# Turned norm in other banks, the key projection in three pieces, and an inverse deviation by a GpSimd power

## The chip, the cores and the metric

The kernel runs on one core of one Trainium2 chip. The metric is the device time of one execution in microseconds, the median of several runs; lower is better. TensorE multiplies (PE; its weight loads are PEld), VectorE is DVE, ScalarE is ACT, GpSimd is POOL, SyncE is SP and only issues DMAs.

## The reference

Four images of 256 channels and 32 x 32 points pass a convolution-attention block, a multi-head attention and a mixture of experts. Cut to what matters here:

```python
n = h * w                                     # 1024 points an image
k = conv1x1(xA, wk, bk).reshape(b, IC, n)     # IC = 128
v = conv1x1(xA, wv, bv).reshape(b, IC, n)
q = conv1x1(xA, wq, bq).reshape(b, IC, n)
attn = softmax(einsum('bcn,bcm->bnm', v, q), axis=2)
av = einsum('bcn,bnm->bcm', k, attn)
avw = (einsum('oc,bcn->bon', wwg, av) - bn1_m) * scale1 + bn1_b
o = (conv1x1(avw, wout, bout) - bn2_m) * scale2 + bn2_b
x = relu(o + xA)
t = to_tokens(x)                              # (4, 1024, 256)
t = t + attention(_ln_t(t), w_qkv, w_out, b_out)    # 8 heads
t = t + experts(_ln_t(t))                           # 8 experts, 2 for each token
out = from_tokens(t)

def _ln_t(v, eps=1e-05):
    m = mean(v, axis=-1); s = var(v, axis=-1)
    return (v - m) / sqrt(s + eps)
```

## The kernel before, in words

The kernel is written engine by engine: each engine has its own list of instructions, and semaphores order them. It has three parts: the convolution part (to about 290 us of the span), the heads' attention, and the experts. The change lies in the first part, which runs four times, once for each image (`tokens(b, last)` on TensorE at L1098, ScalarE at L843, VectorE at L1620 and SyncE at L444). Such a run is called a block here. The part also prepares the experts' weights: ScalarE scales each of 32 weight parts and rounds it to 16 bits (`split_weights`, L840 and L841), GpSimd subtracts to get the low half (L666) and then issues the load of the part after next (L649). Eight parts belong to each block.

A block on TensorE, in order:

1. `scores` (8 tiles of 128 points, three 16-bit products each for high and low halves) and `weigh` (L1122, with the exponentials of ScalarE), over a ring of three banks of PSUM (`PP[0]` to `PP[2]`; two banks in the fourth block). Each `PP` is 128 x 1024 in f32. The weighted sum gathers in `PP[3]`.
2. The output product of two halves into `PP[0]` and `PP[1]`, as soon as VectorE has made `y1` from `PP[3]` (L1656).
3. `project_q(b + 1, 0)`: the first half of the next block's q projection, into `PP[0]` (L1039).
4. The tokens turned by products with an identity that also holds the router's weights (L1154), into `PP[1]`, `PP[3]` and `PP[2]` (`TURNED`). VectorE takes their statistics (L1669, L1598, L1600) and ScalarE copies them out (L864, L865).
5. `project_q(b + 1, 1)`, `project_v(b + 1)` into `PP[1]`, `project_k(b + 1)` into `PP[2]` (L1064: eight blocks of 128 points, two f32 products each, which the profile shows as 32 records of L1023).
6. A wait for the low halves of q and v, which VectorE makes (L1531, L1536), since the next step overwrites their banks.
7. The normed tokens turned: 8 transposes into `PP[0]` and 8 into `PP[1]` (L1173). ScalarE copies each bank as the high half (L880), VectorE makes the low half (L1700).
8. The queries and keys of the heads (`u` of 0 to 3, L1194, banks `PP[2]`, `PP[3]`, `PP[0]`, `PP[1]` through `qk_bank`), evicted by ScalarE as high half (L890) and by VectorE as low half (L1709), and stored. The buffer has two places, so `u` = 2 waits until the store of `u` = 0 has landed.
9. The heads' values into `PP[2]` and `PP[3]` (L1205), evicted by ScalarE (L896) and VectorE (L1718). The next block's first scores wait for all four low halves.

Between 4 and 7 lies the normalisation. VectorE adds epsilon to the variance (L1600), ScalarE takes the square root (L868), VectorE the reciprocal (L1681), and then eight tensor-scalar operations subtract the mean and multiply, from SBUF to SBUF (L1689). ScalarE's order there is: the tokens' copies, the square root, `keep_q` (L827), `keep_v` (L831), `split_weights(b, 5)`, the copies of the turned norm. VectorE's order is: normalisations, two small sums for the router (L1691, L1693), low half of q, low half of v, `keep_k` (L1610: adds the bias to all keys), low halves of the turned norm, the residual's bias (L1703), low halves of the queries.

In the fourth block (`last`) there is no next image: its q, v and k steps are left out, TensorE also turns and multiplies the router's weights (`router_turned`, `router_weights`), and `split_weights(b, 5)` comes behind that.

GpSimd goes through the 32 parts in order, and has a hand-written inverse root for the later norms (`tail_rstd`, L715).

## Time and profile before

| | us |
|---|---|
| median of 3 runs | 1182.17 |
| lowest and highest run | 1179.77, 1188.64 |
| profiled execution, span from first to last instruction | 1183.2 |
| PE busy | 1105.0 (93%) |
| DVE busy | 818.8 (69%) |
| ACT busy | 628.7 (53%) |
| POOL busy | 600.2 (51%) |

The profile gives the span of the execution it was taken from; that execution's device time is not listed apart. A row of a timeline has the start in us from the start of the span, the duration in us, engine, line, operation, what is written from what, shapes, a count where equal rows are merged, and in brackets the time that the engine stood idle before it with what ended the idle time. A row of the chain has start, duration and what the end of the program waited for just then.

### The profile page before, as it was taken

The numbers are of one execution on the slowest core, as the hardware profiler recorded it, in microseconds if no ns is written. First come the engines' busy times: TensorE is split into PE (matmuls) and PEld (weight loads), VectorE is DVE, ScalarE is ACT, GpSimd is POOL, SyncE is SP. The second block draws the span as 40 slices with busy tenths as digits, with TensorE's granted clock in tenths as the row PEclk, the third lists the DMA queues.
The fourth block names the chain that finished last, engine by engine and source line by source line (L and its number), as shares of the span: only waits on it lengthen the run. The fifth ranks groups of instructions, "written<-read, shape, count | busy, mean of one in ns | idle before, by whom it ended". The sixth has DMA issues, their size and how long they took to land.

```text
span 1183.2 us, 28483 instructions
## 1 busy us (share of the span) xinstructions
PE 1105.0 (93%) x10344; PEld 728.7 (62%) x10344; DVE 818.8 (69%) x1493; ACT 628.7 (53%) x1144; POOL 600.2 (51%) x513
## 2 busy tenths in 40 slices
PE   7999999978999999999999989898999999999995
PEld 4454645434444454555445545687899988989883
DVE  4666566766788788788878892768555656655773
ACT  3566676546677666766775665453333333333332
POOL 3424242314888763775477546167545445544540
PEclk9999999989999999999999999999999999999999
DMA  5356842626123230433243213723333233323328
GB/s 173 89 181 211 311 160 94 184 69 196 51 56 87 82 82 29 104 100 98 68 115 91 60 43 100 303 38 77 53 54 54 43 52 55 46 46 47 46 38 289
DMA packets 98884, 120.60 MB, mean 102 GB/s; under 512 B 29024, under 2 KB 76064, under 8 KB 98112
## 3 DMA queue, kind: packets, MB, share of 16 engines
q1 hardware_dynamic: 75280, 70.40, 20.3%
q0 software_dynamic: 20400, 42.08, 15.9%
q10 hardware_dynamic: 3072, 6.30, 1.5%
q8 instruction: 89, 1.46, 0.5%
q14 instruction: 43, 0.35, 0.1%
HBM read 73.10 MB, written 45.47 MB: 100 GB/s over the span
## 4 chain that ended last, share of the span: by engine, by line
PE 70%; DVE 11%; issue 6%; DMA 6%; ACT 3%; DVEq 3%; POOL 1%; SPq 1%; ACTq 0%; POOLq 0%
PE PP L1023 21%; PE PP L1448 11%; PE PP L1307 9%; PE PP L1333 8%; PE PP L1122 3%; DVE mxp L1739 3%; PE PP L1254 3%; PE PP L1194 3%; PE PP L1039 3%; PE PP L1322 2%; PE PP L1317 2%; DMA res_d<-WORK,lb 2%; PE PP L1154 1%; DVEq L2016 1%; DVE WORK L2017 1%
## 5 line engine op out<-in xcount | busy, mean ns | idle before, releaser
L953 ACT ACTIVATE WB<-PP 128x512 f32<-128x512 f32 x512 | 268.6, 606 | 146.1 <-PE PP L1333 146.0
L1739 DVE TENSOR_REDUCE mxp<-PP 128x2 f32<-128x1024 f32 x242 | 287.0, 1219 | 62.3 <-PE PP L1254 62.0
L993 ACT ACTIVATE WORK<-PP,b1c 128x256 f32<-128x256 f32 (+1 forms) x320 | 139.4, 450 | 239.4 <-PE PP L1023 191.7
L699 POOL TENSOR_TENSOR WB<-WB 128x1024 f32<-128x1024 f32 x84 | 197.8, 2358 | 89.4 <-PE PP L1322 58.7
L782 POOL DMA_INDIRECT res_d<-WORK,lb x70 | 117.6, 1680 | 157.8 <-DVE WORK L2034 144.7
L1448 PE MATMUL PP<-WB,WORK 128*128 x1704 | 193.8, 274 | 0.0
L1023 PE MATMUL PP<-WORK,WB 128*128 128x256 f16 (+1 forms) x1552 | 175.9, 273 | 2.4 <-DVE WORK L2003 1.7
L1448 PEld LDWEIGHTS PP<-WB,WORK 128*128 128x128 f16 x1704 | 165.2, 98 | 19.6
L1023 PE MATMUL PP<-WORK 128*128 128x128 f16 (+6 forms) x1086 | 161.1, 300 | 11.3 <-DVE WORK L1656 3.6
L1023 PEld LDWEIGHTS PP<-WORK,WB 128*128 (+1 forms) x1552 | 152.2, 102 | 22.2 <-issue 4.8
L1333 PE MATMUL PP<-WORK 97*128 97x256 f16 x1024 | 158.0, 277 | 6.7 <-ACT WB L953 4.2
L666 POOL TENSOR_TENSOR WB<-WORK,WB 128x1024 f16<-128x1024 f32 x32 | 68.8, 2151 | 168.4 <-ACT WORK L841 168.3
L1023 PEld LDWEIGHTS PP<-WORK 128*128 128x128 f16 (+1 forms) x1086 | 100.5, 118 | 73.2 <-issue 22.6
L1307 PE MATMUL PP<-WB,WORK 128*32 128x256 f32 x2048 | 139.4, 390 | 2.9 <-ACT WB L939 1.6
L1333 PEld LDWEIGHTS PP<-WORK 97*128 97x128 f16 x1024 | 84.1, 98 | 80.2 <-ACT WB L953 46.1
L2017 DVE TENSOR_TENSOR WORK<-WORK 128x512 f16<-128x512 f32 (+1 forms) x160 | 101.6, 635 | 13.0 <-issue 1.3
L742 POOL DMA_INDIRECT list_d<-meta,idx x64 | 62.6, 978 | 59.3 <-issue 15.6
L2028 DVE SCALAR_TENSOR_TENSOR WORK<-PP,WORK 128x512 f32<-128x512 f32 (+1 forms) x40 | 25.2, 631 | 97.0 <-PE PP L1448 84.2
L772 POOL DMA_INDIRECT WORK<-rows_d,lb x70 | 71.7, 1025 | 37.9 <-issue 35.5
L1307 PEld LDWEIGHTS PP<-WB,WORK 128*32 128x32 f32 x2048 | 56.1, 110 | 52.6 <-issue 31.7
L2015 DVE CAST WORK<-WORK 128x512 f16<-128x512 f32 (+1 forms) x160 | 65.3, 408 | 21.1 <-ACT WORK L993 16.6
L1254 PE MATMUL PP<-WB 32*128 32x512 f16 x484 | 48.4, 387 | 10.9 <-DVE mxp L1739 5.9
(319 smaller groups left out, 1205.1 us busy)
## 6 DMA issues: line engine op xcount, KB each, us to landing
WORK<-in_L_ffn_W_dram POOLq DMA_DIRECT2D x32, 512.0 KB, 4.3
res_d<-WORK SPq DMA_DIRECT2D x8, 1024.0 KB, 5.2
late_d<-WB POOLq DMA_DIRECT2D x1, 6144.0 KB, 19.3
WB<-late_d ACTq DMA_DIRECT2D x3, 2048.0 KB, 14.0
v_d<-WORK SPq DMA_DIRECT2D x4, 1024.0 KB, 5.2
WORK<-q_hi_d SPq DMA_DIRECT2D x16, 256.0 KB, 3.7
WORK<-v_d SPq DMA_DIRECT2D x8, 512.0 KB, 5.6
WORK<-k_hi_d SPq DMA_DIRECT2D x16, 256.0 KB, 3.9
```

The costliest lines, as they stand in the source:

```text
L699: pool.tensor_tensor(PS[n % 2], PR[n % 3][:, 0], PR[n % 3][:, 1], ALU.add).then_inc(s("pair_kept"), 1)
L772: pool.indirect_dma_start(xs[t % 2][:, a].rearrange("p s c -> p (s c)"), None, rows_d[0:(B if t >= EARLY else B - 1) * N, :], bass.Indirec ...
L782: pool.indirect_dma_start(res1_d[:, :], bass.IndirectOffsetOnAxis(ap=lb[:, t % LISTS, a, 1:2], axis=0), ysb[u][:, a], None, compute_op=ALU ...
L953: act.activation(PR[n % 3][:, c // 2, c % 2 * 2:c % 2 * 2 + 2], SCORES[m % 3] .rearrange("p (h n) -> p h n", h=2), ACT.Exp).then_inc(s("e_ ...
L993: act.activation(hid[:, k, 0:width], hidden_bank(k)[:, 0:width], ACT.Gelu, bias=b1c[:, bass.ds(e, 1), k], scale=1.0 / WSCALE)\
L1023: mm = pe.matmul(dst, lhsT, rhs, start=(n == 0), stop=(n == len(pairs) - 1))
L1254: mm = pe.matmul(PP[2 + h // 2][:, h % 2 * HALF:(h % 2 + 1) * HALF], QM[rows_at, g, at:at + P], KM[rows_at, g, k * HALF:(k + 1) * HALF], s ...
L1307: pe.matmul(WEIGHED[h * D:(h + 1) * D, 0:QN], VV[par][:, 2 * s4 + i, h * D:(h + 1) * D], PR[n % 3][:, i, h], start=(s4 + i == 0), stop=(s4 ...
L1333: mm = pe.matmul(SCORES[m % 3][:, i * QN:(i + 1) * QN], KP[g][0:QK_ROWS + 1, h, j * P:(j + 1) * P], QP[0:QK_ROWS + 1, g, h, q:q + QN], sta ...
L1448: mm = pe.matmul(PP[2][:, u * HALF + a * C:u * HALF + (a + 1) * C], lhsT, rhs, start=(n == 0), stop=(n == len(pairs) - 1))
L1739: dve.tensor_reduce(mxp[:, n // 4 % 2, i, h:h + 2, k], PP[2 + h // 2][:, :].rearrange("p (h n) -> p h n", h=2), X_AXIS, ALU.max).then_inc( ...
L2017: dve.tensor_tensor(hs[u][:, 1, k, 0:width], hid[:, k, 0:width], hs[u][:, 0, k, 0:width], ALU.subtract).then_inc(s("hs_kept"), 1)
```

## The change

The diff, cut to its core. The turned norm goes to `PP[3]` and `PP[0]` in the first three blocks, the queries and keys to `PP[1]`, `PP[3]`, `PP[2]`, `PP[0]`, the values to `PP[1]` and `PP[3]`. The key projection is cut into blocks 0 and 1 (ahead of the output product), 2 to 4 (behind the values' projection) and 5 to 7 (behind the transposes), evicted by VectorE in two parts. GpSimd makes the inverse deviation with one `pow` after its part 4 of each block. ScalarE's split of part 5 moves between `keep_q` and `keep_v`. TensorE's waits for the evictions of the turned norm now stand at the products that need them, whose order changes. VectorE's two small sums and the second part of the keys move behind the low halves of the turned norm.

```diff
+K_FIRST, K_NORM = 2, 5
         def qk_bank(u, last):
-            return PP[(2, 3, 2, 0)[u]] if last else PP[(u + 2) % 4]
+            return PP[(2, 3, 2, 0)[u]] if last else PP[(1, 3, 2, 0)[u]]
+        def turned_norm_bank(c, last):
+            return PP[c] if last else PP[(3, 0)[c]]
+        def value_bank(part, last):
+            return PP[2 + part] if last else PP[(1, 3)[part]]
...
+            pool.memset(half8[:, :], -0.5)
...
+            def inverse_deviation(b):
+                pool.wait_ge(s("stat_kept"), b + 1)
+                pool.tensor_tensor(small[:, 3], small[:, 1], half8[:, :], ALU.pow).then_inc(s("sd_kept"), 1)
...
                 if i + 2 < len(parts):
                     load_part(i + 2)
+                if i % 8 == 4:
+                    inverse_deviation(i // 8)
...
-                act.wait_ge(s("stat_kept"), b + 1)
-                act.activation(small[:, 2], small[:, 1], ACT.Sqrt).then_inc(s("sd_kept"), 1)
                 if not last:
                     keep_q(b + 1)
+                    split_weights(b, 5)
                     keep_v(b + 1)
...
-                else:
-                    split_weights(b, 5)
...
-                    act.activation(lnT[:, c, 0], PP[c][:, :], ACT.Copy).then_inc(s("lnT_kept_a"), 1)
+                    act.activation(lnT[:, c, 0], turned_norm_bank(c, last)[:, :], ACT.Copy)\
+                       .then_inc(s("lnT_kept_a"), 1)
...
-            def project_k(n):
-                if n:
+            def project_k(n, blocks):
+                if n and blocks[0] == K_FIRST:
                     pe.wait_ge(s("tk_kept_a"), 3 * n)
-                for t in range(NT):
+                for t in blocks:
...
-                            "k_made" if t == NT - 1 else None)
+                            "k_made" if t in (K_FIRST - 1, NT - 1) else None)
...
+                    elif i == 1:
+                        pe.wait_ge(s("vt_kept_a"), FREE + b)
                     elif i == 2 and not last:
-                        pe.wait_ge(s("k_kept"), b + 1)
-                        pe.wait_ge(s("vt_kept_a"), FREE + b)
+                        pe.wait_ge(s("k_kept"), 2 * (b + 1))
...
+                if not last:
+                    pe.wait_ge(s(f"ld_{'xy'[(b + 1) % 2]}0"), (b + 1) // 2 * 16 + 16)
+                    pe.wait_ge(s(f"ld_{'xy'[(b + 1) % 2]}1"), (b + 1) // 2 * 16 + 16)
+                    project_k(b + 1, range(K_FIRST))
                 for c in range(CC):
                     for h in range(2):
                         pe.wait_ge(s("y1_kept"), b * 2 + (h + 1))
...
+                        if g == 2 and c == 0 and not last:
+                            pe.wait_ge(s("k_kept"), 2 * (b + 1) + 1)
...
                     project_v(b + 1)
-                    project_k(b + 1)
-                    pe.wait_ge(s("q_low"), b + 2)
-                    pe.wait_ge(s("v_low"), b + 2)
+                    project_k(b + 1, range(K_FIRST, K_NORM))
...
                 for c in range(CC):
+                    if c and not last:
+                        pe.wait_ge(s("q_low"), b + 2)
                     for t in range(NT):
                         pe.wait_ge(s("ln_kept"), b * NT + (t + 1)) if c == 0 else None
-                        mm = pe.transpose(PP[c][:, t * P:(t + 1) * P], ln[:, t, c * P:(c + 1) * P], identf[:, :])
+                        mm = pe.transpose(turned_norm_bank(c, last)[:, t * P:(t + 1) * P],
+                                          ln[:, t, c * P:(c + 1) * P], identf[:, :])
                     mm.then_inc(s("lnT_made"), 1)
-                pe.wait_ge(s("lnT_kept_a"), b * 2 + 2)
                 if not last:
-                    pe.wait_ge(s("k_kept"), b + 2)
+                    project_k(b + 1, range(K_NORM, NT))
+                    pe.wait_ge(s("v_low"), b + 2)
...
-                    for w, d in ((0, 0), (1, 0), (0, 1)):
-                        if u == 0 and d:
-                            pe.wait_ge(s("lnT_kept_v"), b * 2 + 2)
-                        for c in range(CC):
...
+                    if not last and u == 2:
+                        pe.wait_ge(s("k_kept"), 2 * (b + 2))
+                    for w, d, c in ((0, 0, 0), (1, 0, 0), (0, 0, 1), (1, 0, 1), (0, 1, 0), (0, 1, 1)):
+                        if u == 0 and w == 0:
+                            pe.wait_ge(s("lnT_kept_v" if d else "lnT_kept_a"), b * 2 + c + 1)
...
-            def keep_k(n):
-                dve.wait_ge(s("k_made"), n + 1)
+            def keep_k(n, part):
+                first, end = (0, K_FIRST) if part == 0 else (K_FIRST, NT)
+                here = slice(first * P, end * P)
+                dve.wait_ge(s("k_made"), 2 * n + part + 1 if n else 2)
...
+                if not last:
+                    keep_k(b + 1, 0)
                 for c in range(CC):
                     dve.wait_ge(s("cv_made"), b * 2 + (c + 1))
...
-                dve.wait_ge(s("sd_kept"), b + 1)
-                dve.reciprocal(small[:, 3], small[:, 2])
-                dve.drain()
...
+                dve.wait_ge(s("sd_kept"), b + 1)
                 for t in range(NT):
                     dve.tensor_scalar(ln[:, t], tok[:, t], mv[:, t, 0:1], small[:, 3, t:t + 1],
                                       ALU.subtract, ALU.mult).then_inc(s("ln_kept"), 1)
-                dve.tensor_tensor(lgp[:, 0], lgp[:, 0], lgp[:, 1], ALU.add)
-                dve.drain()
-                dve.tensor_tensor(lg0[:, b], lgp[:, 0], per_expert(lb0[:, :], NT), ALU.add)
                 if not last:
                     q_low_half(b + 1)
                     v_low_half(b + 1)
-                    keep_k(b + 1)
...
+                if not last:
+                    keep_k(b + 1, 1)
                 dve.wait_ge(s("ln_kept"), b * NT + NT)
                 dve.tensor_tensor(tok, tok, bob.unsqueeze(1).broadcast_to((P, NT, C)), ALU.add)\
                    .then_inc(s("res0_kept"), 1)
+                dve.tensor_tensor(lgp[:, 0], lgp[:, 0], lgp[:, 1], ALU.add)
+                dve.drain()
+                dve.tensor_tensor(lg0[:, b], lgp[:, 0], per_expert(lb0[:, :], NT), ALU.add)
```

## Rows read from the trace of the kernel before

**Rows 1.** The page, part 4: shares of the chain that ended last.

```profile
PE 70%; DVE 11%; issue 6%; DMA 6%; ACT 3%; DVEq 3%; POOL 1%; SPq 1%; ACTq 0%; POOLq 0%
```

**Rows 2.** The chain in order of time, second block (start us, us, what).

```profile
112.23 0.82 DVE WORK L1656
...
113.10 3.70 PE PP L1023 x8
...
127.37 3.57 PE PP L1023 x32
130.94 0.89 issue
131.83 1.08 PE PP L1173 x8
...
145.46 10.56 PE PP L1023 x72
...
157.74 1.30 PE PP L1023 x6
```

**Rows 3.** Timeline of VectorE, second block.

```profile
125.14 0.17 DVE L1600 TENSOR_SCALAR small<-mv 128x8 f32<-128x8 f32 x1
...
126.23 2.67 DVE L1689 TENSOR_SCALAR WORK<-WORK,mv,small 128x256 f32<-128x256 f32 x8 [0.18 <-issue]
...
130.46 1.28 DVE L1536 SCALAR_TENSOR_TENSOR WORK<-PP,vec,WORK 128x1024 f16<-128x1024 f32 x1
...
147.60 2.35 DVE L1709 SCALAR_TENSOR_TENSOR WORK<-PP,WORK 128x1024 f16<-128x1024 f32 x2 [4.79 <-ACT WORK L890]
```

**Rows 4.** Timeline of TensorE, second block, fourth block and start of attention.

```profile
134.93 10.53 PE L1194 MATMUL PP<-WORK 128*128 128x512 f16 x48 [1.16 <-ACT WORK L880]
...
268.04 1.06 PE L1023 MATMUL PP<-wrc,WB 128*128 128x8 f32 x8 [1.11 <-ACT WORK L880]
...
302.29 0.64 PE L1322 MATMUL PP<-WB,onesf 128*32 128x256 f32 x8 [1.23 <-POOL WB L699]
```

**Rows 5.** Timeline of ScalarE, second block and start of attention.

```profile
124.32 1.28 ACT L868 ACT_TABLE_LOAD   x1
...
125.73 1.10 ACT L827 ACTIVATE WORK<-PP,vec 128x1024 f16<-128x1024 f32 x1
127.41 1.11 ACT L831 ACTIVATE WORK<-PP,vec 128x1024 f16<-128x1024 f32 x1 [0.59 <-PE PP L1039]
...
129.37 1.05 ACT L841 ACTIVATE WORK<-WORK 128x1024 f32<-128x1024 f32 x1
...
146.54 1.98 ACT L890 ACTIVATE WORK<-PP 128x1024 f16<-128x1024 f32 x2 [3.10 <-DMA q_lo_d<-WORK]
...
290.60 1.28 ACT L953 ACT_TABLE_LOAD   x1
```

**Rows 6.** Timeline of GpSimd, second block and one hand-written inverse root.

```profile
130.50 2.13 POOL L666 TENSOR_TENSOR WB<-WORK,WB 128x1024 f16<-128x1024 f32 x1 [16.65 <-ACT WORK L841]
...
442.26 0.20 POOL L721 TENSOR_SCALAR small<-small 128x8 int32<-128x8 int32 x1 [0.16 <-issue]
...
446.58 0.20 POOL L730 TENSOR_TENSOR small<-small 128x8 f32<-128x8 f32 x1
```

**Rows 7.** Timeline of all engines, two places where VectorE and GpSimd meet.

```profile
32.36 0.29 DVE L1628 TENSOR_SCALAR WORK<-WORK,rinv 128x128 f32<-128x128 f32 x1
32.51 2.12 POOL L666 TENSOR_TENSOR WB<-WORK,WB 128x1024 f16<-128x1024 f32 x1 [3.32 <-ACT WORK L841]
32.56 2.88 DVE L1582 TENSOR_SCALAR WORK<-WB 128x1536 f16<-128x1536 f32 x1
...
224.73 2.12 POOL L666 TENSOR_TENSOR WB<-WORK,WB 128x1024 f16<-128x1024 f32 x1 [2.28 <-ACT WORK L841]
...
225.19 1.74 DVE L1628 TENSOR_SCALAR WORK<-WORK,rinv 128x128 f32<-128x128 f32 x1
```

**Rows 8.** The chain in order of time, fourth block.

```profile
273.71 5.22 DMA WORK<-in_L_ffn_W_dram
```

More of the change, by code:

```diff
@@ L1204, in tokens @@
                         pe.wait_ge(s("qlo_kept"), FREE + b * 4 + n)
-                    product(PP[2 + t // 4][:, (t % 4) * C:(t % 4 + 1) * C],
+                    product(value_bank(t // 4, last)[:, (t % 4) * C:(t % 4 + 1) * C],
                             [(lnT[:, c, d, t * P:(t + 1) * P], wqkv16[:, w, c, 2 * C:3 * C])
@@ L1690, in tokens @@
                                       ALU.subtract, ALU.mult).then_inc(s("ln_kept"), 1)
+                if not last:
+                    q_low_half(b + 1)
+                    v_low_half(b + 1)
+                for c in range(CC):
+                    dve.wait_ge(s("lnT_kept_a"), b * 2 + (c + 1))
+                    dve.tensor_tensor(lnT[:, c, 1], turned_norm_bank(c, last)[:, :], lnT[:, c, 0], ALU.subtract)\
+                       .then_inc(s("lnT_kept_v"), 1)
+                if not last:
+                    keep_k(b + 1, 1)
+                dve.wait_ge(s("ln_kept"), b * NT + NT)
+                dve.tensor_tensor(tok, tok, bob.unsqueeze(1).broadcast_to((P, NT, C)), ALU.add)\
+                   .then_inc(s("res0_kept"), 1)
                 dve.tensor_tensor(lgp[:, 0], lgp[:, 0], lgp[:, 1], ALU.add)
@@ L1693, in tokens @@
                 dve.tensor_tensor(lg0[:, b], lgp[:, 0], per_expert(lb0[:, :], NT), ALU.add)
-                if not last:
-                    q_low_half(b + 1)
-                    v_low_half(b + 1)
-                    keep_k(b + 1)
-                for c in range(CC):
-                    dve.wait_ge(s("lnT_kept_a"), b * 2 + (c + 1))
-                    dve.tensor_tensor(lnT[:, c, 1], PP[c][:, :], lnT[:, c, 0], ALU.subtract)\
-                       .then_inc(s("lnT_kept_v"), 1)
-                dve.wait_ge(s("ln_kept"), b * NT + NT)
-                dve.tensor_tensor(tok, tok, bob.unsqueeze(1).broadcast_to((P, NT, C)), ALU.add)\
-                   .then_inc(s("res0_kept"), 1)
                 for u in range(4):
```

29 lines of the change are left out of this document (15 added, 14 removed).

## The prediction, made before the changed kernel ran

> **What bounds the kernel now.** I read the page's chain of waits first, then the chain in order of time for one block of the convolution part, then the timelines of ScalarE, VectorE and GpSimd for the same block. TensorE carries 70% of the chain [rows 1], so a stretch matters only where TensorE stands still. The change touches the first 290 us of the span, where four blocks (one for each image) follow each other; the first three have the same form and repeat the same three gaps within 0.1 us, so I show the second block. In its chain [rows 2] the reader should see TensorE work without a break except in three places: it waits while VectorE makes y1 (112.23 to 113.10, 0.9 us), it waits from 130.94 to 131.83 (0.89 us, called "issue"; the code waits for v_low, which VectorE finishes at 130.46 + 1.28 = 131.74 [rows 3]), and it waits behind its transposes until ScalarE has evicted both halves (1.16 us in front of 134.93 [rows 4]). That is 2.96 us a block, 8.9 us in three blocks, and the change can't bring more there than this. That is 0.75% of the time.
>
> The profiled execution spans 1183.2 us; its own device time is not listed beside it. The median of the runs, 1182.17, lies 1.0 below the span, so I subtract what I find from 1182.2.
>
> **Key projection in three pieces.** The 32 records of the key projection take 3.57 us [rows 2], 0.112 each, so two blocks cost 0.89, and twice three blocks 1.34 each. The first piece stands where TensorE waits for y1 and fills that gap exactly: it ends at 112.2 + 0.89 = 113.1, when the first half of y1 is there. Its 0.89 is hidden by the wait; without that cover it would cost what it takes off later, nothing net. Its eviction on VectorE stands between y1 and the scaled sum, where VectorE would wait for the output product anyway. The loads it waits for were issued a whole block earlier. The middle piece ends at 128.71 and the transposes can begin there instead of at 131.83. The last piece stands behind the transposes, where TensorE waited for ScalarE. So all three gaps are filled, if what the transposes need arrives in time; that is now late next.
>
> **Power instead of square root.** ScalarE drops one table load (1.28 us) and one small activation in each block [rows 5], VectorE one reciprocal. Variance plus epsilon is ready at 125.14 + 0.17 = 125.31 and the normalisation begins at 126.23 [rows 3], 0.92 later. With the power on GpSimd the time between is two hand-overs of some 0.08 us (as the 0.08 from the end of L841 at 129.37 + 1.05 [rows 5] to GpSimd's subtraction at 130.50 [rows 6]) and the power itself, which no row shows. Its bounds: 0.20 us, one multiplication of that shape, and 4.5 us, the whole hand-written inverse root of this kernel on GpSimd (442.26 to 446.78, the first and the last of its 13 steps [rows 6]). Between ends so far apart the nearest row is the single instruction of that shape; a power must do more for each element, so I take 0.7. Then the normalisation begins where it began, near 126.2. What is queued behind the waiting power on GpSimd is the next subtraction of the weight split, which has nothing to do until ScalarE has split; nobody else waits for it.
>
> **What the freed ScalarE does next.** This is the term that decides. Without the table load ScalarE keeps q at 124.32 rather than 125.73 [rows 5], and the change puts the split of weight part 5 directly behind it, ahead of keeping v. The split's second activation ended 3.0 us after the start of the eviction ahead of it (127.41 to 130.42 [rows 5]); now it ends 3.0 after 124.32, and GpSimd's subtraction of that part starts at 127.4 instead of 130.50 [rows 6]. Before, it fell behind the eight normalisations of 126.23 to 128.90 [rows 3]; now it falls into the middle of them. What then happens stands in [rows 7]. A VectorE tensor-scalar from SBUF to SBUF of 0.29 us takes 1.74 when it begins inside a GpSimd subtraction of 2.12, and ends 0.08 behind it (225.19 + 1.74 against 224.73 + 2.12). And at 32.51 the subtraction came between two VectorE operations that stood directly behind each other (from 32.36 and 32.56): it took its normal 2.12, and the second of them took 2.88 and ended after it. The normalisations are of that kind. So I expect three or four of eight to be done at 127.4 and the rest to stand until 129.5; at 0.32 each (2.67 for eight) the last ends at 130.8.
>
> The Trainium skill has a rule that speaks against the change here (SBUF — State Buffer, Who interferes with whom): a VectorE operation in a two-port mode, and an SBUF-to-SBUF tensor-scalar can be one, and a GpSimd operation exclude each other, whoever starts first keeping the pair for its whole instruction. By that rule VectorE's next normalisation stands behind the subtraction, as above; a reading by which both just share would give the sum without the hold, further down. The trace agrees with the lock (1.74 us against 0.29).
>
> **Sum of a block.** With the last normalisation at 130.8, the low half of q follows (1.28 [rows 3]) and frees bank 0 at 132.1; only then come the second half's eight transposes (1.0 of the 1.08 in [rows 2] until the next can start), 133.1; then the last key piece, 1.34, and the query product starts at 134.4 instead of 134.93. ScalarE's eviction of the second half (0.97) ends at 134.2 and the low half on VectorE at 135.6, ahead of the products that now ask for them one by one, in the order the change gives them. Gain 0.5 us. The value product and the next scores are next to be asked: scores wait for all four low halves, the last at 147.60 + 2.35 = 149.95 [rows 3], held up by a store that had to land first (3.10 us of wait [rows 5]); the value product ends near 156.02 less four times 1.30 = 150.8 [rows 2], a slack of 0.9. VectorE now has the rest of the keys in front of the first low half and comes 0.4 later there, so slack and gain just meet and nothing is lost. Three blocks give 1.5 us.
>
> **The fourth block** keeps its banks, and has no key projection. VectorE saves a reciprocal and its hand-over in front of the normalisation, 0.3. And TensorE no longer waits for both evictions before the router product: 1.11 us of wait in front of 268.04 [rows 4]. From it hang an eviction, the split of part 5, GpSimd and a weight load of 5.22 us, all on the chain [rows 8], so most of it, 1.0, reaches the end. That is 1.3. Banks of the first three blocks, VectorE's two small sums behind the residual and one more memset at the start cost nothing that anybody waits for: bounds 0 to 0.3 us.
>
> The table load at the head of the second part (290.60, 1.28 [rows 5]) goes too, since no square root is left behind the exponentials. I count 0 of it: TensorE waits 1.23 us at 302.29 for GpSimd [rows 4], which waits for a store that no activation table delays, so TensorE would wait 2.5 there instead; at most it gives 1.28.
>
> Sum: 1.5 + 1.3 = 2.8, so 1182.2 - 2.8 = 1179.4.
>
> **Rivals.** *No hold.* The normalisations run on, GpSimd comes behind them, and the last is done at 128.9. For it speaks that they are issued without a wait between them; against it the row at 32.56. Then q's low half ends at 130.2, the transposes at 131.2, the key piece at 132.5: 2.4 a block, 7.2 in three (the low halves move 1.5 with it, and meet the scores of 148.4), with the fourth block 8.5: 1173.7.
>
> *A slow power.* Each of the four blocks has it on its path. At 2.4 us, half-way up to the hand-written root, it ends at 127.8; the subtraction is then ready behind it on the same engine and may win the pair, so the normalisations run from 130.0 to 132.6 and the query product starts at 136.1, 1.2 later than before; the fourth block loses 0.7. Together 4.3 us: 1186.5. At 4.5 it is 3.4 a block and 2.8 in the fourth: 1195. It turns slower than before from about 1.3 us on. For it speaks that no power is in the trace, against it that an operation of 128x8 there takes 0.20 us [rows 6].
>
> The Trainium skill (GPSIMD Engine Reference, Instruction dispatch) states about 6 us for the first call into newly loaded code. Once, in the first block, that would be an estimate of 5.4 us lost, 1184.8; no row shows such a first call, so it gets 0.03 of the slow power's chance.
>
> **Chances and range.** Forecast with the hold 0.50, no hold 0.25, slow power 0.20 (the first call within it), anything else 0.05. The likeliest's own range is 1176 to 1184: a power of 0.2 to 1.1 us, and the runs of before, which themselves lie 1179.8 to 1188.6. The whole range reaches down over the no-hold case with the table load counted, and up over the slow power to some 3 us: 1171 to 1190. A measurement of this kernel can tell about 1% from no change, 11.8 us. More than that faster asks for every gap filled and a lucky run (0.08); slower, for a power above 4 us (0.08); the rest, 0.84, is no change by that measure.
>
> **What would show it.** Right: in the second block a GpSimd subtraction lies inside the eight normalisations, one of which takes about 2 us; TensorE shows no gap at y1, a wait ahead of the second half's transposes; the query product starts 0.3 to 0.8 earlier against the end of the weighing. No square root between the blocks, and one table load for exponentials in the whole part. Wrong: eight normalisations in 2.7 us beside a running subtraction (no hold), a power row above 1.3 us (slower), or a gap in front of the scores, where the stores would then set the end.

## The result and the profile after

The changed kernel takes 1191.18 us (median of 20 runs, 1188.29 to 1195.97), the kernel before 1184.70 in the runs beside it: a ratio of 1.0067, 95% interval 1.0053 to 1.0080. That is slower by 0.7%, within the 1% that I had called no change, but 11.8 us above the forecast and just outside the range. Of the 11.8 us 2.5 are the base: I had counted from 1182.2, the median of three runs. The profiled execution of the changed kernel takes 1191.1 us, with a span of 1189.2.

I compare the two traces by marks: in each block the start of y1 and of the query/key product, and the first sum of the attention part (302.29 before, [rows 4]). The starts are those of the timelines of VectorE and TensorE.

| us | first y1 | y1 to query/key product, blocks 1, 2, 3 | query/key product to next y1 | last y1 to first sum | first sum |
|---|---|---|---|---|---|
| before | 49.39 | 22.76, 22.70, 22.69 | 40.08, 40.08, 50.58 | 54.01 | 302.29 |
| after | 51.70 | 25.22, 23.17, 25.22 | 40.96, 41.52, 50.94 | 54.11 | 312.84 |
| difference | 2.31 | 2.46, 0.47, 2.53 | 0.88, 1.44, 0.36 | 0.10 | 10.55 |

By these marks the loss arises ahead of attention. They are of one execution each: the first sum comes 10.55 us later, but the span is only 6.0 longer, so 4.5 us come back behind it. The instructions behind the first sum are the same in every kernel here, and yet they take between 872.7 us (fill, below) and 880.9 (before); I leave that open, read places from the marks, and take what a step is worth in all from the times. The loss has five places, and the second block shows the first two. VectorE after, second block:

```profile
130.78 0.17 DVE L1620 TENSOR_SCALAR small<-mv 128x8 f32<-128x8 f32 x1
132.85 4.68 DVE L1713 TENSOR_SCALAR WORK<-WORK,mv,small 128x256 f32<-128x256 f32 x8 [1.90 <-POOL small L674]
```

GpSimd after, same stretch:

```profile
131.05 1.67 POOL L674 TENSOR_TENSOR small<-small,half 128x8 f32<-128x8 f32 x1 [11.56 <-DVE small L1620]
132.91 2.13 POOL L679 TENSOR_TENSOR WB<-WORK,WB 128x1024 f16<-128x1024 f32 x1 [0.20 <-ACT WORK L856]
```

The power takes 1.67 us, so the norm starts 1.90 after the variance instead of 0.92 [rows 3]. The subtraction of split part 5 stands right behind the power, takes its full 2.13, and the eight norm operations take 4.68 instead of 2.67. The Trainium skill (SBUF — State Buffer, Who interferes with whom) says that of a VectorE operation in a two-port mode and a GpSimd operation the one who issues first keeps the shared port pair for its whole instruction and the other blocks; by that rule the eight would grow by about one subtraction, and the trace agrees, with 2.01. Who issued first the rows do not settle: the first of the eight is the one that is held (2.34 us long), and it starts 0.06 us ahead of the subtraction.

The third place is behind the hold. TensorE after, first block, the second, with its scores, and the third:

```profile
69.06 2.66 PE L1192 MATMUL PP<-identf,WORK 128*128 128x128 f32 x8 [0.89 <-DVE WORK L1713]
72.59 1.97 PE L1192 MATMUL PP<-identf,WORK 128*128 128x128 f32 x8 [0.87 <-DVE WORK L1551]
74.36 2.77 PE L1036 MATMUL PP<-WORK,WB 128*128 128x128 f32 x12
76.92 11.41 PE L1215 MATMUL PP<-WORK 128*128 128x512 f16 x48
...
138.78 1.09 PE L1192 MATMUL PP<-identf,WORK 128*128 128x128 f32 x8 [0.86 <-DVE WORK L1551]
139.71 1.50 PE L1036 MATMUL PP<-WORK 128*128 128x128 f32 x12
141.05 10.52 PE L1215 MATMUL PP<-WORK 128*128 128x512 f16 x48
...
158.10 5.48 PE L1036 MATMUL PP<-WORK 128*128 128x512 f16 x24 [1.29 <-DVE WORK L1734]
...
199.94 2.81 PE L1192 MATMUL PP<-identf,WORK 128*128 128x128 f32 x8 [0.89 <-DVE WORK L1713]
203.47 1.97 PE L1192 MATMUL PP<-identf,WORK 128*128 128x128 f32 x8 [0.72 <-DVE WORK L1551]
```

Nearly the same waits, but in the first block the transposes behind them took 1.97 instead of 1.09, the key piece 2.77 instead of 1.50 and the product 11.41 instead of 10.52. The windows of that stretch say why; PEclk, the granted clock as a share of 2.4 GHz, is the column behind the five busy times:

```profile
60.00:71.40 11.40, 10.43 (x46) 6.08 (x45) 8.39 (x26) 6.41 (x10) 4.61 (x3) 1.00 0.36 102
71.40:74.60 3.20, 2.33 (x12) 2.14 (x12) 3.20 (x3) 1.02 (x1) 0.00 (x0) 0.57 0.34 136
74.60:77.20 2.60, 2.60 (x13) 2.41 (x13) 1.52 (x3) 1.02 (x1) 0.00 (x0) 0.50 0.00 0
...
136.00:142.00 6.00, 5.06 (x31) 3.46 (x32) 6.00 (x9) 2.05 (x2) 0.15 (x1) 1.00 0.95 351
196.00:202.00 6.00, 5.03 (x23) 2.83 (x22) 4.46 (x8) 2.65 (x3) 4.34 (x3) 0.96 0.14 16
202.00:205.50 3.50, 2.78 (x13) 2.35 (x13) 3.50 (x4) 1.05 (x2) 0.00 (x0) 0.50 0.34 123
```

In the first block (and in the third, 0.50 from 202 to 208) the granted clock fell from 2.4 to 1.2 GHz, in the second it did not. What TensorE did before is alike in all three: eight transposes fed one by one by the held norm (2.66 to 2.81 us), then a wait for q's low half (0.72 to 0.87). In the first block the clock fell at about 71.9, within that wait. In the third it was down by 202.0, while the slow transposes still ran, and the wait began only at 202.75; so there the wait did not bring it down.

The fourth place is the 1.29 us in front of the scores at 158.10. The chain of waits, in order of time, leads through it (pieces between are left out):

```profile
132.85 4.68 DVE WORK L1713 x8
137.53 1.21 DVE WORK L1551
...
138.78 1.09 PE PP L1192 x8
...
148.95 0.45 SPq L477
...
149.45 6.15 DMA q_lo_d<-WORK
...
155.68 1.03 ACT WORK L903
...
156.73 1.24 DVE WORK L1734
```

The store of the second query part's low half takes 6.15 us to land and alone is 12.8% of the chain between 112 and 160 us; the fourth part needs its buffer.

The fifth place is in the first block, at 40 us. VectorE and GpSimd before, then after:

```profile
39.73 0.96 DVE L1586 SCALAR_TENSOR_TENSOR WORK<-WB,WORK 128x768 f16<-128x768 f32 x1
...
39.80 2.88 POOL L666 TENSOR_TENSOR WB<-WORK,WB 128x1024 f16<-128x1024 f32 x1 [4.04 <-ACT WORK L841]
```

```profile
39.94 2.12 POOL L679 TENSOR_TENSOR WB<-WORK,WB 128x1024 f16<-128x1024 f32 x1 [4.05 <-ACT WORK L856]
...
40.31 2.57 DVE L1606 SCALAR_TENSOR_TENSOR WORK<-WB,WORK 128x768 f16<-128x768 f32 x1 [0.53 <-issue]
```

Before, VectorE came first and GpSimd waited (2.88 instead of 2.12); after, GpSimd came first, VectorE took 2.57 instead of 0.96, and the first y1 is 2.3 us late.

In the fourth block nothing is gained: variance to norm is 1.89 us (271.19 to 273.08) instead of 1.30 (260.75 to 262.05), and the wait ahead of the router product is gone (1.11 before, [rows 4]). At the head of attention the table load is gone and TensorE waits 2.16 for GpSimd instead of 1.23, as predicted in kind (I had 2.5):

```profile
312.84 0.64 PE L1342 MATMUL PP<-WB,onesf 128*32 128x256 f32 x8 [2.16 <-POOL WB L714]
```

### The profile page after: what moved, and what is told of

Read it like the earlier page. It is cut to its first block, busy times and chain, and to the rows that moved or that the text cites. A ratio compares the mean times of both kernels' runs of the same rounds, so it can differ in the third digit from the quotient of the medians.

```text
span 1189.2 us, 28475 instructions
## 1 busy us (share of the span) xinstructions
PE 1116.1 (94%) x10344; PEld 734.4 (62%) x10344; DVE 826.4 (69%) x1493; ACT 618.3 (52%) x1132; POOL 606.4 (51%) x518
## 3 DMA queue, kind: packets, MB, share of 16 engines
q1 hardware_dynamic: 75280, 70.40, 20.2%
## 4 chain that ended last, share of the span: by engine, by line
PE 68%; DVE 12%; issue 5%; DMA 5%; POOL 3%; DVEq 2%; ACT 2%; SPq 1%; POOLq 0%; ACTq 0%
PE PP L1036 21%; PE PP L1468 11%; PE PP L1327 9%; PE PP L1353 8%; PE PP L1135 4%; DVE mxp L1764 3%; PE PP L1274 3%; PE PP L1342 2%; PE PP L1337 2%; PE PP L1215 2%; PE PP L1173 1%; DVE WORK L1713 1%; POOL res_d L797 1%; PE PP L1052 1%; DMA WORK<-v_d 1%
## 5 line engine op out<-in xcount | busy, mean ns | idle before, releaser
L1036 PE MATMUL PP<-WORK,WB 128*128 128x256 f16 (+1 forms) x1552 | 178.9, 275 | 2.4 <-DVE WORK L2028 1.7
L1036 PEld LDWEIGHTS PP<-WORK,WB 128*128 (+1 forms) x1552 | 155.5, 104 | 22.6 <-issue 5.4
```

The source lines that it names most:

```text
L1036: mm = pe.matmul(dst, lhsT, rhs, start=(n == 0), stop=(n == len(pairs) - 1))
```

## The experiments

Each was timed against the kernel before on the same chip, 12 runs unless said; ratios are to before. Theory A is the account above: power, hold, clock and store, and the meeting at 40 us.

| run | median us | ratio (95%) | first y1 | y1 to product | product to next y1 | last y1 to first sum | first sum |
|---|---|---|---|---|---|---|---|
| split_back | 1183.83 | 1.0013 (0.9993 to 1.0032) | 51.88 | 21.17, 21.16, 21.16 | 41.69, 41.47, 52.44 | 55.25 | 306.22 |
| sub_waits | 1182.18 | 0.9985 (0.9963 to 1.0006) | 51.68 | 21.17, 21.17, 21.16 | 41.60, 41.52, 50.77 | 54.96 | 304.03 |
| root_back | 1179.59 | 0.9973 (0.9956 to 0.9990) | 51.92 | 20.27, 20.19, 20.19 | 41.72, 41.53, 50.66 | 54.49 | 300.97 |
| both_back | 1179.83 | 0.9981 (0.9962 to 1.0000) | 52.15 | 20.27, 20.19, 20.19 | 41.26, 42.00, 49.84 | 54.60 | 300.50 |
| power_alone | 1186.01 | 1.0027 (1.0003 to 1.0051) | 49.34 | 23.68, 23.67, 23.66 | 40.08, 40.09, 50.57 | 54.44 | 305.53 |
| pad | 1184.11 | 1.0006 (0.9986 to 1.0026) | 51.88 | 22.77, 22.69, 22.69 | 40.08, 40.08, 48.98 | 56.15 | 305.32 |
| key_one | 1180.19 | 0.9977 (0.9955 to 0.9999) | 51.66 | 20.26, 20.19, 20.20 | 41.27, 41.96, 49.97 | 54.73 | 300.24 |
| split_sixth | 1178.78 | 0.9977 (0.9954 to 1.0000) | 50.56 | 20.26, 20.19, 20.19 | 40.07, 41.21, 50.62 | 57.82 | 300.92 |
| res_later | 1183.27 | 1.0012 (0.9986 to 1.0038) | 51.53 | 20.27, 20.19, 20.19 | 46.53, 42.27, 53.03 | 54.68 | 308.69 |
| res_first | 1180.01 | 0.9969 (0.9951 to 0.9988) | 51.69 | 20.26, 20.20, 20.19 | 40.08, 41.09, 50.65 | 56.21 | 300.37 |
| fill | 1186.66 | 1.0035 (1.0016 to 1.0054) | 51.50 | 24.48, 24.62, 24.69 | 40.07, 40.08, 48.97 | 55.07 | 309.48 |
| third_between (6 runs) | 1194.78 | 1.0098 (1.0064 to 1.0132) | 51.43 | 22.09, 22.10, 22.09 | 44.74, 43.23, 55.01 | 55.37 | 316.06 |

One of these columns holds something that is not of the edits. Ahead of the y1 that follows the third block TensorE waits 1.9 us for VectorE in every kernel, and in some traces the granted clock falls to 1.2 GHz behind that wait. The kernel before has the fall; pad, which does the same work there, has not, and is 1.6 us shorter (48.98 against 50.58). TensorE before, then in pad:

```profile
242.44 3.35 PE L1122 MATMUL PP<-WORK 128*128 128x512 f32 x4 [1.88 <-DVE WORK L1628]
```

```profile
244.94 1.96 PE L1123 MATMUL PP<-WORK 128*128 128x512 f32 x4 [1.88 <-DVE WORK L1629]
```

The traces of after, split_back, power_alone, split_sixth, res_first and third_between have it too, the others not. What decides is open.

**The hold: split_back and sub_waits.** The first puts ScalarE's split back behind the kept value half:

```diff
                     keep_q(b + 1)
-                    split_weights(b, 5)
                     keep_v(b + 1)
+                    split_weights(b, 5)
```

> The kernel after, with one ScalarE step put back: split part 5 again behind the kept value half (before the change's order), so that GpSimd's subtraction of that part comes some 3 us later. Theory A (the hold): the subtraction that stands right behind the power slows the eight norm operations from 2.67 to 4.68 us, TensorE's wait grows and in two blocks its granted clock falls to half. Then the eight take about 2.7 us again, first output row to query/key product goes from 25.2, 23.2 and 25.2 us to about 22.5 in all three blocks, no half clock, and the time falls by 6 to 8 us, to about 1184. Theory B (the power's own 1.67 us is the loss): at most 1 us, 1190. Theory C (the new order of pieces, banks and waits, with the collision at 40 us in the first block): no gain, 1191.

The second leaves ScalarE as it is and lets only GpSimd's subtraction wait:

```diff
                 pool.wait_ge(s("split_hi"), i + 1)
+                if i % 8 == 5 and i // 8 < B - 1:
+                    pool.wait_ge(s("ln_kept"), (i // 8 + 1) * NT)
```

> The kernel after, power and ScalarE's order as they are, with one more wait: in the first three blocks GpSimd's subtraction of split part 5 starts only when the eight norm operations are done. Theory A (the hold alone, and what follows from it, is the larger half of the loss): norm operations 2.67 us, first output row to query/key product about 21.2 us as in the run with the split put back, time 1183 to 1185. Rival (the gain of the split put back came from ScalarE's order, the value half kept earlier): norm operations 2.67 us too, but the time at 1188 or above.

VectorE and GpSimd in the second block of sub_waits:

```profile
129.43 2.67 DVE L1715 TENSOR_SCALAR WORK<-WORK,mv,small 128x256 f32<-128x256 f32 x8 [1.89 <-POOL small L674]
...
132.24 2.13 POOL L681 TENSOR_TENSOR WB<-WORK,WB 128x1024 f16<-128x1024 f32 x1 [2.95 <-DVE WORK L1715]
```

The norm takes 2.67 us again and y1 to product 21.2 us in all three blocks of both (22.5 was expected of split_back), 2.0 less than in the second block of after, where the clock stayed up, and 4.0 less than in the two where it fell. In time that is 0.5% (1.0013 against 1.0067) and 0.8% (0.9985), 6 and 10 us, all of the loss in the second case. The one that leaves ScalarE's order alone gains at least as much, so it is the hold and not that order. What split_back lacks against sub_waits lies mostly behind the product of the third block (52.44 against 50.77), and there split_back's trace has the fall of the clock just shown and that of sub_waits has not.

**The power: root_back, both_back and power_alone.** The first two have square root and reciprocal again, both_back also the split behind the value half:

```diff
+                act.wait_ge(s("stat_kept"), b + 1)
+                act.activation(small[:, 2], small[:, 1], ACT.Sqrt).then_inc(s("sd_kept"), 1)
...
+                dve.wait_ge(s("sd_kept"), b + 1)
+                dve.reciprocal(small[:, 3], small[:, 2])
+                dve.drain()
...
-                if i % 8 == 4:
-                    inverse_deviation(i // 8)
```

> The kernel after, with ScalarE's square root and VectorE's reciprocal again in the place of the GpSimd power; all else as after, split part 5 early too. Theory A: the square root waits for the variance ahead of the kept query half and the split, so GpSimd's subtraction starts some 3 us later and misses most of the norm operations: about 2.7 to 3.3 us for the eight, and the time falls to about 1184 to 1186, though the value half is kept later. Theory B: 0.9 us in each of four blocks come back, 1187.5, with the norm operations still held at 4.7 us. Theory C: 1190 to 1191.

> The kernel after with both put back: square root and reciprocal, and split part 5 behind the value half. What is left of the change is the key projection in pieces, the other banks and the moved waits. Theory A: neither hold nor power, the norm starts 1 us earlier than with the power: about 3 us below the run that has only the split put back, 1180 to 1182, below the kernel before by 2 to 4 us. Theory B: 1184 to 1187. Theory C: 1188 to 1191, slower than before.

power_alone is the opposite: the kernel before with the power in the place of those lines.

> The kernel before with nothing of the change but the GpSimd power in the place of square root and reciprocal (ScalarE no longer waits for the variance ahead of the kept query half). Split part 5 stays behind the value half. Theory A: variance to norm goes from 0.92 to 1.9 us, the eight norm operations stay near 2.7, and the loss is about 1 us in each of four blocks at most: 1185 to 1189. Theory B: all of the loss, 1190 to 1192. Theory C: 1184 to 1185, the wait lies beside other work.

GpSimd and VectorE in the second block of power_alone, then VectorE and TensorE in both_back:

```profile
126.28 1.67 POOL L667 TENSOR_TENSOR small<-small,half 128x8 f32<-128x8 f32 x1 [11.56 <-DVE small L1606]
...
128.08 2.67 DVE L1693 TENSOR_SCALAR WORK<-WORK,mv,small 128x256 f32<-128x256 f32 x8 [1.90 <-POOL small L667]
```

```profile
127.68 2.67 DVE L1715 TENSOR_SCALAR WORK<-WORK,mv,small 128x256 f32<-128x256 f32 x8 [0.17 <-issue]
...
151.40 5.48 PE L1036 MATMUL PP<-WORK 128*128 128x512 f16 x24 [1.76 <-DVE WORK L1736]
```

The power alone costs 0.97 us in each of three blocks (23.67 against 22.70) and 0.43 in the last, 3.2 at the first sum. On top of the pieces it costs as much, 0.90, 0.97 and 0.97 (split_back against both_back). Without the power, the early split does no harm (root_back): the square root, which waits for the variance, stands ahead of it on ScalarE, and the norm takes 2.67. And pieces, banks and waits alone give 2.5 us a block up to the query/key product (20.2 against 22.7), about what the filled gaps promise, of which the stretch behind it takes 1.2 and 1.9 back in the first two blocks (41.26 and 42.00 against 40.08): the wait in front of the scores. The time of root_back is 4 us below what was expected of it, that of both_back at the lower end; and though their first y1 is 2.5 to 2.8 us late, root_back is 0.27% faster than the kernel before and both_back 0.19%, with an interval that just reaches 1.

**The meeting at 40 us: pad, key_one and split_sixth.** pad is the kernel before with one more small VectorE operation; key_one is both_back with the first block's keys kept in one operation; split_sixth is res_first (below) with VectorE's last weight low half one token tile later.

```diff
                         keep_k(0)
+                        dve.tensor_copy(half8[:, :], onesf[:, 0:NT])
```

> The kernel before with one more VectorE instruction of some 0.15 us (a copy of 128x8 that nobody reads) in the first block, at the place where the kernel after keeps its first keys in two operations instead of one. Theory A (the 2.3 us that the first block of the kernel after is late at its first output row come from nothing but this shift: at 40 us GpSimd's subtraction gets in before VectorE's second low half of the query, key and value weights): the weights' low half at 40 us takes some 2.6 us instead of 0.96, the first output row starts at 51.7 to 52 instead of 49.4, later blocks as before, and the time is 2 to 3 us above before's. Rival (the late first block needs the other changes): first output row at 49.5, time as before.

```diff
-                        keep_k(0, 0)
-                        keep_k(0, 1)
+                        keep_k(0, None)
```

> Of the change, only pieces, banks and waits (square root and reciprocal back, split part 5 back), and the first block's keys kept in one operation as before. Theory A: the first output row of the first block at 49.4 us again, and the time 2.3 us below the same kernel with two operations (1179.8), about 1177.5. Rival: the first block stays at 52 us, and the time at 1180.

```diff
-                        if b == 0 and 3 <= i <= 5:
-                            split_qkv(i - 3)
+                        if b == 0 and i in (3, 4, 6):
+                            split_qkv((3, 4, 6).index(i))
```

> The kernel of the run with the residual sum first (pieces, banks and waits; square root, reciprocal and split part 5 as before the change), and in the first block VectorE's last low half of the query, key and value weights one token tile later, at about 43 us, between GpSimd's subtractions (39.9 to 42.0 and from 47.2 in that run) instead of against one of them. Theory A (the first block's 2.3 us come from these two operations meeting): the low half takes 0.96 us, the first output row starts at 49.4 us or earlier instead of 51.7, attention's first sum 2 us earlier, and the time 1177 to 1179. Rival (the waiting moves to another place of the first block, or is made up later anyway): first output row at 51 or later, or the time at 1180.

pad, then split_sixth:

```profile
40.24 2.13 POOL L667 TENSOR_TENSOR WB<-WORK,WB 128x1024 f16<-128x1024 f32 x1 [4.04 <-ACT WORK L842]
...
40.61 2.58 DVE L1587 SCALAR_TENSOR_TENSOR WORK<-WB,WORK 128x768 f16<-128x768 f32 x1 [0.53 <-issue]
```

```profile
42.62 0.96 DVE L1606 SCALAR_TENSOR_TENSOR WORK<-WB,WORK 128x768 f16<-128x768 f32 x1
...
44.86 1.85 DVE L1651 TENSOR_SCALAR WORK<-WORK,rinv 128x128 f32<-128x128 f32 x1
```

In pad, the kernel before with one idle operation of 0.16 us, the order is turned round as well (y1 at 51.88), so the late first block needs nothing else of the change. That the added operation turned it is not shown: pad's VectorE was 0.64 us late already ahead of it (its operation at 14.81 before starts at 15.45). And keeping the keys in one operation does not bring the old order back (51.66): this miss says that the second operation is not what does it. In every run GpSimd's subtraction starts 0.44 or 0.45 us after VectorE's scaling of the keys; where VectorE then issues within 0.09 us it is first, and where it issues after 0.53 it is second. What the 0.53 is, stays open. Moved out of the way (split_sixth), the low half takes 0.96, but the scaling of a later tile meets the next subtraction (1.85), and only 1.1 us come back; in the time that can't be seen. In pad the 2.5 us at y1 are 3.0 at the first sum, but its time can be told neither from before's nor from one 3 us longer (1.0006, 0.9986 to 1.0026).

**The store: res_later and res_first**, both on both_back. The first issues the residual's store behind the first two query parts' stores, the second moves the residual's sum up on VectorE:

```diff
-                sp.wait_ge(s("res0_kept"), b + 1)
-                sp.dma_start(res0_d[bass.ds(b * N, N), :]...
                 ...
+                    if u == 1:
+                        sp.wait_ge(s("res0_kept"), b + 1)
+                        sp.dma_start(res0_d[bass.ds(b * N, N), :]...
```

> Of the change, only pieces, banks and waits (square root and reciprocal back, split part 5 back), and the 1 MB store of the residual issued behind the stores of the first two query parts instead of ahead of them. In the second block that run's scores wait 1.76 us for the third part's low half, which waits 3.49 us (ScalarE) for the second part's store. Theory A (the pieces' gain of 2.5 us a block is taken back in part by this store, queued behind the residual's megabyte): ScalarE's wait there shrinks to under 1.5 us, TensorE's 1.76 goes, each of the first three blocks is 1.2 to 1.8 us shorter and the fourth 0.8, 1175 to 1176. Rival (the wait is the collision with the weight loads, or the values then wait for the late residual store): time at 1180 or above.

```diff
-                if not last:
-                    keep_k(b + 1, 1)
                 ...
                 dve.tensor_tensor(tok, tok, bob...
+                if not last:
+                    keep_k(b + 1, 1)
-                dve.tensor_tensor(lgp[:, 0], lgp[:, 0], lgp[:, 1], ALU.add)
                 ...
```

> Of the change, only pieces, banks and waits (square root and reciprocal back, split part 5 back), with VectorE's order after the low halves of the turned norm altered: the residual sum first, then the second part of the keys, and the router's two small sums behind the second query part's low half. The residual's store is then issued some 0.95 us earlier against the query/key product, and the query parts' stores queue behind it for less. Theory A (the second part's store sets the scores' wait): ScalarE's wait for that store shrinks by 0.5 to 0.95 us in each of the first three blocks, the scores' waits of 1.04, 1.76 and 0.72 us to under 0.8, and the time by 1.5 to 2.5 us below 1179.8. Rival (the stores wait for the weight loads of GpSimd's queue, whatever the residual does): waits and time as before, 1179 to 1181.

ScalarE, then TensorE in the second block of res_later, and TensorE in that of res_first:

```profile
147.86 1.02 ACT L904 ACTIVATE WORK<-PP 128x1024 f16<-128x1024 f32 x1 [0.84 <-DMA q_lo_d<-WORK]
150.34 1.02 ACT L904 ACTIVATE WORK<-PP 128x1024 f16<-128x1024 f32 x1 [1.45 <-DMA q_lo_d<-WORK]
156.66 1.02 ACT L910 ACTIVATE WORK<-PP 128x1024 f32<-128x1024 f32 x1 [5.30 <-DMA res_d<-WORK]
```

```profile
157.74 4.06 PE L1037 MATMUL PP<-WORK 128*128 128x512 f16 x18 [2.17 <-ACT WORK L910]
```

```profile
148.85 5.48 PE L1036 MATMUL PP<-WORK 128*128 128x512 f16 x24 [0.86 <-DVE WORK L1733]
```

res_later shows the queue: ScalarE's waits for the query stores shrink from 3.49 and 2.08 us to 0.84 and 1.45. But the residual's store, now last, makes the kept values wait 5.30, as the rival had it, and the block is longer. The gain was taken by a store of the same queue. res_first does what was expected up to the scores: their waits of 1.04, 1.76 and 0.72 become none, 0.86 and none, and the first two blocks are 1.2 and 0.9 us shorter. The third block is longer (50.65 against 49.84), but only by the fall of the clock at its end, which the trace of both_back does not have; the fourth (56.21 against 54.60) gives 1.6 us back. The 1.5 to 2.5 us expected can't be seen in the time: a miss. It is still the best ratio of the study, 0.9969, not to be told from root_back's 0.9973.

**The clock: fill and third_between**, both on the kernel after. One computes part of the second key piece twice, the other moves the third piece:

```diff
                     project_k(b + 1, range(K_FIRST, K_NORM))
+                    project_k(b + 1, range(K_NORM - 2, K_NORM))
```

> The kernel after, with the last two blocks of the second key piece computed twice (8 more products of 128x128 into the same place, some 1.0 us), so that TensorE works through the first of its two waits before the turned norm; the hold stays. Theory A (the time lost in the first and third block is the hold's wait, and beyond it the half clock that follows): the hold keeps ln at 4.7 us, but the transposes, the third key piece and the query/key product run at full clock in both blocks, first output row to query/key product falls from 25.2 to about 23.2 us as in the second block, and the time to about 1186. Rival: the clock falls all the same, or falling it costs nothing, and the time stays at 1190 to 1192.

```diff
                     if c and not last:
+                        project_k(b + 1, range(K_NORM, NT))
                         pe.wait_ge(s("q_low"), b + 2)
```

> The kernel after, with the third key piece moved ahead of the turned norm's second half, into the wait of 0.86 us for the query's low half; the hold stays. Theory A (the clock falls because the held norm operations feed the first eight transposes slowly and a wait follows): with no wait behind them the transposes, and the product after them, run at full clock in more of the three blocks, first output row to query/key product 22.5 to 24, time 1186 to 1189. Rival 1 (the slow transposes alone bring the clock down): half clock in two or three blocks as before, 1189 to 1192. Rival 2 (the third piece is then missed ahead of the product, which waits for ScalarE's copy of the second half instead): a wait of 0.5 to 1.2 us ahead of the product, and the time unchanged.

Windows of three stretches in third_between, its second block's scores, and one window of fill:

```profile
66.00:80.00 14.00, 12.80 (x71) 7.39 (x70) 13.34 (x17) 6.82 (x8) 3.48 (x4) 1.00 0.13 37
132.00:146.00 14.00, 12.80 (x69) 7.39 (x68) 12.59 (x15) 6.82 (x8) 4.04 (x3) 1.00 0.59 217
196.00:212.00 16.00, 14.79 (x75) 8.32 (x74) 13.78 (x25) 8.81 (x10) 4.71 (x4) 1.00 0.13 34
```

```profile
159.12 5.48 PE L1036 MATMUL PP<-WORK 128*128 128x512 f16 x24 [2.58 <-DVE WORK L1734]
```

```profile
136.50:139.00 2.50, 2.04 (x10) 2.05 (x11) 2.50 (x3) 0.69 (x2) 0.00 (x0) 0.52 1.00 391
```

fill came out at the time expected, but not as expected: the wait for q's low half (0.86) was not filled, the clock fell in all three blocks, the second too, and y1 to product stayed at 24.5 to 24.7. It was up again for the product, which took 10.52 in each, and TensorE did not wait in front of the scores. Behind the product the three blocks are 0.89, 1.44 and 1.97 us shorter than in after; but the second had lost 1.45 ahead of it, and some 1.6 of the third is the fall of the clock at its end, which fill's trace does not have. So the time came right in part by luck. In third_between that wait is filled, and up to the product the clock stays at 2.4 GHz in all three blocks, with y1 to product at 22.1 instead of 25.2 in the first and third. That the filled wait kept it up is not shown, since in after it fell in the third block before that wait began and stayed up in the second in spite of it. What the runs show is the hold: with it the clock fell ahead of the product in five of nine blocks (after, fill, third_between), without it in none of twelve (split_back, sub_waits, root_back, both_back; one trace each). Yet third_between is the slowest of all, which no theory had expected; the wait named in the last is there, at 0.23 us instead of 0.5 to 1.2. The key piece delays the second half's transposes, from 20.9 us after y1 (138.78 - 117.88) to 21.2 (139.48 - 118.26), and with them ScalarE's copy, VectorE's residual sum and the stores; the scores wait 2.58, 2.58 and 3.12 us, and behind the first and the third of these waits the clock falls after all (in the first block the row of scores that takes 5.48 above takes 7.03). What TensorE wins ahead of the scores is worth only what the norm, VectorE and the stores let through.

## Why the prediction failed

The forecast had the first sum of attention 2.8 us early, and it came 10.55 late (in the time the miss is smaller, 9.3: a gain of 2.8 forecast, a loss of 6.5 measured). Of these 13.35 us the power is some 2.9 in three blocks, the half clock ahead of the products 4.1, the stretches behind the products 2.7, the first block 2.3 and the fourth 1.4.

*The three gaps* were read rightly and the pieces fill them: 2.5 us a block (both_back) against the 2.4 that I gave the case without a hold. 2.96 was the upper end.

*The power* was the mis-sized term: 0.7 us taken, 1.67 measured, in all four blocks (so no call was dearer for being the first). I chose the lower end since the nearest single instruction of the shape was there. The turning point that I had given, 1.3 us, lies below it. With it the case that happened is the rival of the slow power, with its picture: the subtraction is ready behind the power on the same engine and wins the pair. Even its sum fits what it covered: it had 1.2 us a block at 2.4 and 3.4 at 4.5, so about 0.4 at 1.67 by the same slope, and the second block, where the clock stayed up, lost 0.47.

*The hold* was right in kind and size (2.0 us on the eight), and wrong in place: not after three or four of them, but at their start.

*"Slack and gain just meet and nothing is lost"* is the next step that failed. It took the scores' slack from TensorE's side alone. A second chain runs from the norm through VectorE's residual sum and the store queue to the scores, and what the change does to the norm and to VectorE's order moves that too. With the gaps filled it ends last in all of the first three blocks (1.04, 1.76 and 0.72 us of wait in both_back), and in the changed kernel in the second (1.29). My list of what would prove me wrong named the gap in front of the scores; the sum had nothing for it.

*The clock* was in no term, and is the largest part. Two of three blocks lost about 2 us more up to the product than the one that kept its clock (2.46 and 2.53 against 0.47), and the first another 0.88 in the product. The forecast of 1.5 us gained in the three blocks, less 2.9 for the power and 4.1 for the clock, gives a loss of 5.5; the marks have 5.46.

*The first block* I took as like the others up to y1, and put the shift there at nothing. It cost 2.3 us at y1; how much of that reaches the time is not settled, since pad can't be told from before.

*The fourth block* was to give 1.3, and the step that failed is the one from the wait ahead of the router product through GpSimd to the weight load. In both_back the gain is there up to GpSimd's subtraction, which starts 21.66 us after y1 instead of 23.01. But in the kernel before it starts at the end of VectorE's residual sum, and in both_back in the middle of it. Before, then both_back:

```profile
269.16 2.28 DVE L1703 TENSOR_TENSOR WORK<-WORK 128x2048 f32<-128x2048 f32 x1
...
271.29 2.12 POOL L666 TENSOR_TENSOR WB<-WORK,WB 128x1024 f16<-128x1024 f32 x1 [24.15 <-ACT WORK L841]
```

```profile
266.68 2.28 DVE L1727 TENSOR_TENSOR WORK<-WORK 128x2048 f32<-128x2048 f32 x1
...
267.56 3.39 POOL L679 TENSOR_TENSOR WB<-WORK,WB 128x1024 f16<-128x1024 f32 x1 [21.18 <-ACT WORK L854]
```

It takes 3.39 us instead of 2.12 and ends 25.05 us after y1 against 25.13, so the gain is gone before the weight load behind it [rows 8] is issued; the sum had this meeting at nothing. ScalarE then waits 4.38 us for that load in both_back. In res_first, where the load takes 6.35 us to land, it waits 5.70; why is open. In the changed kernel the power takes the reciprocal's 0.3 and more, the subtraction starts 22.96 us after y1 and takes 2.80, and the time from y1 to the first sum is the same (54.11 against 54.01).

*The table load* gave 0, as predicted.

## What to carry to other kernels

Before a step is moved to another engine, time the operation there once by itself: with 1.90 us from variance to norm in place of 0.92 the saved table load was a loss, and what stood behind the power on that engine came at the worst time. When a wait is filled, follow each operand of the next consumer back along its own chain, through stores and buffers too: filling TensorE's gaps gave 2.5 us a block, and a store queue took 1.2 and 1.9 of it back in two blocks. An operation of GpSimd that is nobody's bottleneck still needs a place: here one wait for the norm (sub_waits) was worth 0.8% of the time. And before a mark of one trace is put down to an edit, look at the same stretch in a trace that the edit can't have touched: 1.6 us of the third block came and went with the clock.

## What the runs showed of the hardware that I had not expected

A GpSimd power of two 128x8 tensors takes 1.67 us each time, in the first block as in the last, against 0.20 for the operations of that shape in [rows 6]. The granted clock fell in some blocks and not in others that did the same: behind slowly fed transposes it fell to 1.2 GHz in the first and third block and not in the second, and at the end of the third block it fell behind a wait of 1.88 us in the kernel before and not in pad. Where VectorE's residual sum, which has two inputs in SBUF, was running, GpSimd's subtraction took 3.39 us instead of 2.12. And the order of VectorE and GpSimd at one place turned round for a shift that left their distance the same to 0.01 us.
